# The clamp of a distance matrix moves from VectorE to ScalarE in a two-layer convolution kernel

## The chip, the cores and the metric

The kernel runs on all 8 cores of one Trainium2 chip, the same program on each core, with 16 of the 128 samples per core and no traffic between the cores. The metric is the device time in microseconds (us) of the slowest core.

## The reference, cut to what matters

Each sample is a 1024 x 14 x 14 image, that is 1024 channels of S = 196 pixels. `_gn` is a group norm with 32 groups.

```python
# layer 0, on f = _gn(x) as (B, 1024, 196)
sq = jnp.sum(f * f, axis=1)
G = jnp.einsum('bks,bkt->bst', f, f)
d2 = jnp.maximum(sq[:, :, None] + sq[:, None, :] - 2.0 * G, 0.0)
norm = jnp.where(d2 > 0, jnp.sqrt(jnp.where(d2 > 0, d2, 1.0)), 0.0)
D_ = norm * dist                      # dist: constant 196 x 196
D = D_ / jnp.sum(D_, axis=1).reshape(B, S, 1)
# M = D applied to a constant vector; x = x + M * f
# layer 1, on _gn(x): conv 1x1 1024->256, (y+1)^2, batch norm;
#   conv 3x3 256->256, (y+1)^2, batch norm; conv 1x1 256->1024, (y+1)^2, batch norm
#   x = x + (result + _gn(x))
```

## The kernel before, in words

A core works through its 16 samples in four quads of four. Every matmul operand is split into a high part and a low part (`f_hi_of` on ScalarE, `f_lo_of` on VectorE), and a product is made of high x high, high x low and low x high. Layer 1 is three stages of matmuls on TensorE: `conv1` (lines 1158 and 1163), `conv2` (line 1181, the 3x3 convolution as four transformed rows) and `conv3` (line 1199). `step(q)` runs them for quad q, and in between it runs layer 0 for the four samples of quad q + 1. Before the first step there is a prologue, written out line by line on each engine, which runs layer 0 for samples 0 to 3 alone, splits the weights (ScalarE copies the high parts, lines 531 and 631; GpSimd subtracts for the low parts, line 374, and adds up rows of w2, lines 364 to 369) and derives the batch norm's scales (`batchnorm`, lines 693 to 708, on VectorE).

There is no planner: the order on each engine is the order of the calls. The engines hand over by semaphores, and an engine that waits holds back everything behind the waiting instruction.

The path of one sample n through layer 0 is this. TensorE makes the Gram matrix in `gram(n)` (pixels 0 to 127 against all 196, in `gram_ps`) and `corner(n)` (the last 68 pixels against themselves, in `corner_ps`). VectorE takes the squared norms off the diagonal (`diag_of`, lines 797 and 801). ScalarE copies the high x low product out of PSUM (`copy_hl`, lines 441 and 442). TensorE adds the transposed product and minus half of the squared norm of the column pixel (`add_rows`, lines 1108 to 1115). VectorE then forms the sum in `clamp(n)`: lines 811 and 812 add the copied product to what stands in PSUM, and lines 815 and 816 multiply by two and take the minimum with the squared norm of the row pixel. ScalarE's `root_d(n)` (lines 447 and 448) takes the root of squared norm minus that value. VectorE's `damp` (lines 824 and 826) multiplies with the constant table, TensorE's `sum_rows` (lines 1124 and 1125) and VectorE's `new_m` (lines 832 to 836) form the vector, TensorE's `spread_m` (lines 1099 and 1101, which `add_rows` shares) spreads it over the partitions, ScalarE's `gain_of` (line 465) turns it into a factor, and VectorE's `x1_of` (line 740) multiplies the sample in place. ScalarE's `square_of_x1` (line 457) and two small matmuls (line 1143) give the statistics of the second norm.

Each of the distance operations comes as a pair: one of 128 partitions x 196 elements for the first 128 pixels, one of 68 x 68 for the corner. `d0` and `d1` in SBUF hold the matrix from `clamp` to `sum_rows`.

Two calls around the clamp matter for its order. In a step VectorE runs `clamp(n)`, `rows_of`, `diag_of(n + 1)`, `damp(n)` and so on, and ScalarE runs `copy_hl(n)`, `root_d(n)`, `square2`, `copy_hl(n + 1)`, `square2`, `h2_hi_of`, `root_d(n + 1)`, `center`. In the prologue VectorE runs `clamp(2)`, `x1_of(1)`, `batchnorm()`, `group_var(1, 0)`, `damp(2)`, and later `clamp(3)`, `scale_of(1, 0)`, `damp(3)`; ScalarE runs `gain_of(0)`, `root_var(0, 1)`, `root_d(1)`, `w2_hi_of(0, 0)`, `center(0, 3)`.

Of the kernel before, what the change touches and what calls it, by code (L numbers as in the profile page):

```python
# [5 lines left out]
F32 = mybir.dt.float32  # L6
# [5 lines left out]
P = 128  # L12
# [30 lines left out]
def build(nc, x, weights, bn, identity, consts, out):  # L43
# [6 lines left out]
    with ExitStack() as ctx:  # L50
        def sb(name, shape, dt=F32):
            return ctx.enter_context(nc.sbuf_tensor(name, shape, dt))

        def sem(name):
            return ctx.enter_context(nc.semaphore(name))
# [17 lines left out]
        ones = sb("ones", [P, 1])  # L73
        minus_half_eye = sb("minus_half_eye", [P, P])

        m0 = sb("m0", [P, 2])
        m1 = sb("m1", [S1, 2])
        sq0 = sb("sq0", [P, 2])
        sq1 = sb("sq1", [S1, 2])
        hl0 = sb("hl0", [P, 2, S], F32R)  # L80
# [90 lines left out]
        def corner_of(n):  # L171
            return conv_ps[BANKS - 1] if n == 1 else corner_ps
# [40 lines left out]
        hl_copied = sem("hl_copied")  # L213
        clamp_chain = sem("clamp_chain")
        clamped = sem("clamped")
# [24 lines left out]
        def after(eng, s, value):  # L240

            if value > 0:
                eng.wait_ge(s, value)
# [18 lines left out]
        def _(sp):  # L262
# [7 lines left out]
            for n in range(2):  # L270
# [4 lines left out]
                if n == 0:  # L275
                    sp.dma_start(group_mean, consts[:, S + S1:]).then_inc(group_mean_loaded, 16)
            sp.dma_start(minus_half_eye[:, :], identity).then_inc(eye_loaded, 16)
            sp.dma_start(const[:, 0:S + S1], consts[:, 0:S + S1]).then_inc(const_loaded, 16)
# [137 lines left out]
        def _(act):  # L416
# [21 lines left out]
            def copy_hl(n):  # L438
                act.wait_ge(diag_done, n + 1)
                after(act, clamped, n - 1)  # L440
                nc.scalar.activation(hl0[:, n % 2], gram_ps[n % 2][:, S:2 * S], ACT.Copy)
                nc.scalar.activation(hl1[:, n % 2], corner_of(n)[0:S1, S1:S1 + S], ACT.Copy).then_inc(hl_copied, 1)

            def root_d(n):
                s = n % 2
                act.wait_ge(clamped, n + 1)
                nc.scalar.activation(d0[:, s], d0[:, s], ACT.Sqrt, bias=sq0[:, s:s + 1], scale=-1.0)
                nc.scalar.activation(d1[:, s], d1[:, s], ACT.Sqrt, bias=sq1[:, s:s + 1], scale=-1.0
                                     ).then_inc(rooted, 1)

# [235 lines left out]
        def _(dve):  # L686
# [106 lines left out]
            def diag_of(n):  # L793
                s = n % 2
                dve.wait_ge(gram_done, n + 1)
                after(dve, diag_done, n)
                nc.vector.tensor_tensor_reduce(
                    out=dump0[:, :, :], in0=gram_ps[s][:, 0:2 * S].rearrange("p (a n) -> p a n", a=2)[:, :, 0:P],
                    in1=eye_once_twice[:, :, :].bitcast(F32),
                    scale=1.0, scalar=0.0, op0=ALU.mult, op1=ALU.add, accum_out=sq0[:, s:s + 1])  # L800
                nc.vector.tensor_tensor_reduce(
                    out=dump1[:, :, :], in0=corner_of(n)[0:S1, 0:2 * S].rearrange("p (a n) -> p a n", a=2)[:, :, 0:S1],
                    in1=eye_once_twice[0:S1, :, 0:S1].bitcast(F32),
                    scale=1.0, scalar=0.0, op0=ALU.mult, op1=ALU.add, accum_out=sq1[:, s:s + 1]
                    ).then_inc(diag_done, 1)

            def clamp(n):
                s = n % 2
                dve.wait_ge(hl_copied, n + 1)
                dve.wait_ge(rows_added, n + 1)  # L810
                nc.vector.tensor_tensor(d0[:, s], gram_ps[s][:, 0:S], hl0[:, s].bitcast(F32), ALU.add)
                nc.vector.tensor_tensor(d1[:, s], corner_of(n)[0:S1, 0:S1], hl1[:, s, P:S].bitcast(F32), ALU.add
                                        ).then_inc(clamp_chain, 1)
                dve.wait_ge(clamp_chain, n + 1)
                nc.vector.tensor_scalar(d0[:, s], d0[:, s], 2.0, sq0[:, s:s + 1], ALU.mult, ALU.min)
                nc.vector.tensor_scalar(d1[:, s], d1[:, s], 2.0, sq1[:, s:s + 1], ALU.mult, ALU.min
                                        ).then_inc(clamped, 1)

# [80 lines left out]
            def step(q):  # L899
# [35 lines left out]
                if e:  # L935
                    diag_of(n)
                    stat_pieces(n + 3, range(0, 2))
                    stat_pieces(n + 3, range(2, 4))
                    clamp(n)
                rows_of(q, 0, 0)  # L940
# [4 lines left out]
                if e:  # L945
                    moments_of(b + 2)
                    new_m(n)
                    clamp(n + 1)
                    group_var(0, b + 2)
# [22 lines left out]
                if e:  # L972
                    f_lo_of(1, n)
                    clamp(n + 2)
                    f_lo_of(1, n + 1)
                    diag_of(n + 3)
# [5 lines left out]
                if e:  # L982
                    clamp(n + 3)
                add_last(a, 3)
# [21 lines left out]
            def eyes():  # L1006
                dve.wait_ge(eye_loaded, 16)
                nc.vector.tensor_scalar(eye_once_twice[:, 1], minus_half_eye[:, :], 2.0, None, ALU.mult)
                nc.vector.tensor_copy(eye, minus_half_eye[:, :])
                nc.vector.tensor_scalar(minus_half_eye[:, :], minus_half_eye[:, :], -0.5, None, ALU.mult  # L1010
                                        ).then_inc(eye_done, 1)
# [20 lines left out]
            moments_of(1)  # L1032
            clamp(0)
            diag_of(1)
            damp(0)
            new_m(0)
            group_var(0, 1)
            clamp(1)
            scale_of(0, 1)
# [6 lines left out]
            new_m(1)  # L1046
            clamp(2)
            x1_of(1)
# [4 lines left out]
            center(1, 1)  # L1053
            clamp(3)
            scale_of(1, 0)
# [19 lines left out]
        def _(pe):  # L1075
# [12 lines left out]
            def corner(n):  # L1088
                f = f_room[:, room_of(n // 2), n % 2]
                after(pe, clamped, n if n >= 3 else n - 1)  # L1090
                for c in range(CJ):
                    last = nc.tensor.matmul(corner_of(n)[0:S1, 0:S1 + S], f[:, c, 0, P:S],  # L1092
                                            f[:, c].rearrange("p a n -> p (a n)")[:, P:2 * S],
                                            start=c == 0, stop=False, skip_group_check=True)
                last.then_inc(gram_done, 1)
# [8 lines left out]
            def add_rows(n):  # L1104
# [8 lines left out]
                                 skip_group_check=True)  # L1113
                spread_pixels(n, sq0, sq1, minus_half_eye[:, :], start=False)
                nc.tensor.matmul(corner_of(n)[0:S1, 0:S1], sq1[:, s:s + 1].to_broadcast([S1, S1]),
                                 minus_half_eye[0:S1, 0:S1], start=False, stop=True, skip_group_check=True
                                 ).then_inc(rows_added, 1)
# [254 lines left out]
```

## Time and profile before

| what | value |
| --- | --- |
| two timed runs | 387.93 us and 401.76 us, median 394.85 us |
| profiled execution, device time | 387.89 us |
| its span, slowest core (core 1) | 386.1 us (the 8 cores: 383.9 to 386.1 us) |
| TensorE matmuls busy | 321.8 us (83% of the span) |
| VectorE busy | 311.8 us (81%), 749 instructions |
| ScalarE busy | 237.4 us (61%), 356 instructions |
| GpSimd busy | 188.9 us (49%), 195 instructions |

PE is TensorE's matmuls, PEld its weight loads, DVE is VectorE, ACT is ScalarE, POOL is GpSimd, SP is SyncE. The span runs from the first to the last instruction of the core; 1.8 us of the device time lie around it. The busy share is an average over stages that are limited by different engines, so it has to be read by stretch: the prologue lasts to about 80 us, the steps with layer 0 in them from there to 338 us, and the last step, without layer 0, to the end.

### The profile page before, as it was taken

The numbers are of one execution on the slowest core, as the hardware profiler recorded it, in microseconds if no ns is written. First come the engines' busy times: TensorE is split into PE (matmuls) and PEld (weight loads), VectorE is DVE, ScalarE is ACT, GpSimd is POOL, SyncE is SP. The second block draws the span as 40 slices with busy tenths as digits, with TensorE's granted clock in tenths as the row PEclk, the third lists the DMA queues.
The fourth block names the chain that finished last, engine by engine and source line by source line (L and its number), as shares of the span: only waits on it lengthen the run. The fifth ranks groups of instructions, "written<-read, shape, count | busy, mean of one in ns | idle before, by whom it ended". The sixth has DMA issues, their size and how long they took to land.

```text
span 386.1 us, 5532 instructions; the slowest of 8 cores (383.9 to 386.1 us)
## 1 busy us (share of the span) xinstructions
PE 321.8 (83%) x1904; PEld 314.5 (81%) x1904; DVE 311.8 (81%) x749; ACT 237.4 (61%) x356; POOL 188.9 (49%) x195
## 2 busy tenths in 40 slices
PE   0183463279999989999999899999998999999895
PEld 0173452279999979999999799999997999899895
DVE  2797687688897999999988999899889998453264
ACT  1434545557757895667669957658498675544453
POOL 0065997026995039999000289691002796920000
PEclk9995565569999999999999999999999999999999
DMA  7950004020400002294000013950000044000035
GB/s 180 324 211 1 0 2 166 1 108 3 168 0 2 0 3 83 89 326 172 0 3 0 2 42 126 306 195 2 0 2 1 3 166 169 0 2 0 1 126 208
DMA packets 8812, 30.79 MB, mean 80 GB/s; under 512 B 848, under 2 KB 2256, under 8 KB 8400
## 3 DMA queue, kind: packets, MB, share of 16 engines
q1 hardware_dynamic: 8784, 30.44, 22.4%
q8 instruction: 15, 0.25, 0.2%
q14 instruction: 13, 0.11, 0.1%
HBM read 17.59 MB, written 12.85 MB: 79 GB/s over the span
## 4 chain that ended last, share of the span: by engine, by line
PE 74%; DVE 13%; ACT 7%; issue 2%; DMA 2%; SPq 0%; ACTq 0%; DVEq 0%
PE conv_ps L1181 26%; PE conv_ps L1199 16%; PE conv_ps L1158 10%; PE gram_ps L1085 6%; PE conv_ps L1163 4%; PE corner_ps L1092 4%; ACT f_room L435 3%; DVE f_room L789 3%; PE gram_ps L1099 3%; DMA x_ring<-x 2%; PE gram_ps L1101 2%; DVE pieces L719 1%; DVE f_room L863 1%; ACT h L475 1%; DVE x_ring L740 1%
## 5 line engine op out<-in xcount | busy, mean ns | idle before, releaser
L343 POOL TENSOR_SCALAR x_ring<-x_ring,u_scale,u_shift 128x196 f32<-128x196 f32 x128 | 128.7, 1020 | 13.4 <-DVE f_room L789 13.1
L1181 PE MATMUL conv_ps<-f_room,w 128*128 128x364 f32 (+1 forms) x576 | 104.6, 336 | 3.0 <-DVE f_room L863 3.0
L1181 PEld LDWEIGHTS conv_ps<-f_room,w 128*128 128x128 f32 x576 | 97.8, 188 | 3.5 <-issue 3.5
L1199 PE MATMUL conv_ps<-h_parts,w 128*128 128x392 f32 x384 | 73.5, 344 | 1.4 <-DVE h_parts L888 1.4
L1199 PEld LDWEIGHTS conv_ps<-h_parts,w 128*128 128x128 f32 x384 | 67.8, 188 | 1.8 <-DVE h_parts L888 1.8
L789 DVE SCALAR_TENSOR_TENSOR f_room<-x_ring,scale,f_room 128x1568 fp32r<-128x1568 f32 (+1 forms) x36 | 60.6, 1706 | 4.9 <-ACT f_room L435 4.8
L435 ACT ACTIVATE f_room<-x_ring,scale 128x1568 fp32r<-128x1568 f32 (+1 forms) x36 | 51.2, 1453 | 12.9 <-DVE scale L775 7.6
L330 POOL TENSOR_TENSOR u_scale<-scale,ones 128x2 f32<-128x2 f32 x8 | 9.1, 1142 | 88.5 <-DVE scale L775 88.2
L1158 PE MATMUL conv_ps<-f_room,w 128*128 128x392 f32 x256 | 51.4, 355 | 0.0
L1158 PEld LDWEIGHTS conv_ps<-f_room,w 128*128 128x128 f32 x256 | 48.2, 197 | 0.0
L1085 PE MATMUL gram_ps<-f_room 128*128 128x392 f32 x128 | 30.1, 384 | 18.4 <-DVE f_room L789 17.9
L895 DVE SCALAR_TENSOR_TENSOR x_ring<-z,bn_scale,x_ring 128x392 f32<-128x392 f32 x64 | 38.2, 634 | 7.4 <-ACT z L523 7.4
L1085 PEld LDWEIGHTS gram_ps<-f_room 128*128 128x128 f32 x128 | 25.6, 215 | 20.7 <-issue 20.0
L523 ACT ACTIVATE z<-conv_ps 128x392 f32<-128x392 f32 x64 | 30.2, 492 | 15.0 <-PE conv_ps L1199 14.8
L719 DVE BATCH_NORM_STATS2 pieces<-x_ring 128x6 f32<-128x392 f32 x64 | 31.5, 553 | 8.5 <-DMA x_ring<-x 8.5
L740 DVE CUSTOM_DVE_ANT_1 x_ring<-x_ring,gain 128x1568 f32<-128x1568 f32 x16 | 28.5, 1783 | 3.9 <-ACT gain L465 3.9
L374 POOL TENSOR_TENSOR w<-x_ring,w 128x384 fp32r<-128x384 f32 (+1 forms) x16 | 21.5, 1368 | 20.2 <-ACT w L531 12.7
L457 ACT ACTIVATE f_room<-x_ring 128x1568 fp32r<-128x1568 f32 x16 | 24.2, 1514 | 4.9 <-DVE moments L740 4.9
L1163 PE MATMUL conv_ps<-f_room,w 128*128 128x392 f32 x128 | 25.5, 341 | 0.0
L374 POOL TENSOR_TENSOR w<-z,w 128x384 fp32r<-128x384 f32 (+1 forms) x7 | 10.9, 1585 | 28.1 <-ACT w L631 21.3
L424 ACT ACTIVATE x_ring<-x_ring,neg_mean 128x1568 f32<-128x1568 f32 x15 | 23.9, 1592 | 0.0
L1143 PEld LDWEIGHTS stat_ps<-moments,const 128*128 128x128 f32 x32 | 5.8, 211 | 22.0 <-issue 13.5
(118 smaller groups left out, 491.5 us busy)
## 6 DMA issues: line engine op xcount, KB each, us to landing
x_ring<-x SPq DMA_DIRECT2D x14, 784.0 KB, 7.3
out<-x_ring SPq DMA_DIRECT2D x14, 784.0 KB, 3.7
x_ring<-weights SPq DMA_DIRECT2D x2, 1152.0 KB, 17.2
x_ring<-x SPq DMA_DIRECT2D x4, 392.0 KB, 7.1
out<-x_ring SPq DMA_DIRECT2D x4, 392.0 KB, 2.7
x_ring<-weights SPq DMA_DIRECT2D x1, 1024.0 KB, 5.6
z<-weights SPq DMA_DIRECT2D x1, 768.0 KB, 8.3
h<-weights SPq DMA_DIRECT2D x1, 256.0 KB, 9.9
```

Of the source, the lines that this page charges most:

```text
L343: last = nc.gpsimd.tensor_scalar(at[:, j], at[:, j], u_scale[:, n % 2:n % 2 + 1], u_shift[:, n % 2, j:j + 1], ALU.mult, ALU.add)
L374: last = nc.gpsimd.tensor_tensor(low[:, at], whole[:, at], high[:, at].bitcast(F32), ALU.subtract)
L435: nc.scalar.activation(f_of(n, 0)[:, js], x_ring[:, n // 2 % SLOTS, n % 2, js], ACT.Identity, scale=scale[norm][:, n // 2 % SLOTS, n % 2:n ...
L719: last = nc.vector.bn_stats(pieces[:, s, a, :], row[:, a])
L740: nc.vector.tensor_tensor_reduce(out=at, in0=at, in1=gain[:, s].unsqueeze(1).to_broadcast([P, CJ, S]), scale=1.0, scalar=0.0, op0=ALU.mult ...
L789: nc.vector.scalar_tensor_tensor(f_of(n, 1)[:, js], x_ring[:, slot, s, js], scale[norm][:, slot, s:s + 1], f_of(n, 0)[:, js].bitcast(F32), ...
L895: nc.vector.scalar_tensor_tensor(at, z[:, j % ZB].rearrange("p (s n) -> p s n", s=2), bn_scale[:, BN_LAST + j:BN_LAST + j + 1], at, ALU.mu ...
L1085: nc.tensor.matmul(gram_ps[s][:, 0:2 * S], f[:, c, 0, 0:P], f[:, c].rearrange("p a n -> p (a n)"), start=c == 0, stop=False, skip_group_ch ...
L1158: nc.tensor.matmul(conv_ps[bank][:, 0:2 * S], w1[:, w, j * MID + m * P:j * MID + (m + 1) * P], fb[0][:, :, j], start=(j == 0 and w == 0), ...
L1163: last = nc.tensor.matmul(conv_ps[bank][:, 0:2 * S], w1[:, 0, j * MID + m * P:j * MID + (m + 1) * P], fb[1][:, :, j], start=False, stop=(j ...
L1181: last = nc.tensor.matmul(to, w2[:, w, i, k, dx * MID + m * P:dx * MID + (m + 1) * P], points_of(q, k, f)[:, i, :, GROUP * (left + dx - 1) ...
L1199: last = nc.tensor.matmul(conv_ps[bank][:, 0:2 * S], w3[:, w, (k * CJ + j) * P:(k * CJ + j + 1) * P], h2_parts[:, f, k, 2 * (pair % 2):2 * ...
```

## The change

Half of the squared norm is now what `diag_of` leaves behind (its reduction scales by 0.5), and the matmuls of `add_rows` multiply it with minus the identity instead of minus half the identity. On VectorE `clamp` becomes `half_distances`: one operation per tile subtracts half the row pixel's squared norm from PSUM and adds the copied product. The two operations of lines 815 and 816 are gone, with the wait between. The result is minus half the squared distance. On ScalarE `root_d` now runs Relu with a scale of -2 on both tiles in place, waits for itself, and runs Sqrt on both tiles without a bias or a scale. `copy_hl` and `corner` wait for VectorE's sum (`summed_d`) where they waited for its clamp. The number of matmuls, DMAs and GpSimd operations is the same. The calls of `clamp` in the order of VectorE are replaced one for one, and three `eyes` lines change a name and a factor.

```diff
-        minus_half_eye = sb("minus_half_eye", [P, P])
+        minus_eye = sb("minus_eye", [P, P])
...
-        sq0 = sb("sq0", [P, 2])
-        sq1 = sb("sq1", [S1, 2])
+        half_sq0 = sb("half_sq0", [P, 2])
+        half_sq1 = sb("half_sq1", [S1, 2])
...
-        clamp_chain = sem("clamp_chain")
+        summed_d = sem("summed_d")
...
             def copy_hl(n):
                 act.wait_ge(diag_done, n + 1)
-                after(act, clamped, n - 1)
+                after(act, summed_d, n - 1)
...
             def root_d(n):
                 s = n % 2
+                act.wait_ge(summed_d, n + 1)
+                nc.scalar.activation(d0[:, s], d0[:, s], ACT.Relu, scale=-2.0)
+                nc.scalar.activation(d1[:, s], d1[:, s], ACT.Relu, scale=-2.0).then_inc(clamped, 1)
                 act.wait_ge(clamped, n + 1)
-                nc.scalar.activation(d0[:, s], d0[:, s], ACT.Sqrt, bias=sq0[:, s:s + 1], scale=-1.0)
-                nc.scalar.activation(d1[:, s], d1[:, s], ACT.Sqrt, bias=sq1[:, s:s + 1], scale=-1.0
-                                     ).then_inc(rooted, 1)
+                nc.scalar.activation(d0[:, s], d0[:, s], ACT.Sqrt)
+                nc.scalar.activation(d1[:, s], d1[:, s], ACT.Sqrt).then_inc(rooted, 1)
...
             def diag_of(n):
...
-                    scale=1.0, scalar=0.0, op0=ALU.mult, op1=ALU.add, accum_out=sq0[:, s:s + 1])
+                    scale=0.5, scalar=0.0, op0=ALU.mult, op1=ALU.add, accum_out=half_sq0[:, s:s + 1])
...
-                    scale=1.0, scalar=0.0, op0=ALU.mult, op1=ALU.add, accum_out=sq1[:, s:s + 1]
+                    scale=0.5, scalar=0.0, op0=ALU.mult, op1=ALU.add, accum_out=half_sq1[:, s:s + 1]
...
-            def clamp(n):
+            def half_distances(n):
                 s = n % 2
                 dve.wait_ge(hl_copied, n + 1)
                 dve.wait_ge(rows_added, n + 1)
-                nc.vector.tensor_tensor(d0[:, s], gram_ps[s][:, 0:S], hl0[:, s].bitcast(F32), ALU.add)
-                nc.vector.tensor_tensor(d1[:, s], corner_of(n)[0:S1, 0:S1], hl1[:, s, P:S].bitcast(F32), ALU.add
-                                        ).then_inc(clamp_chain, 1)
-                dve.wait_ge(clamp_chain, n + 1)
-                nc.vector.tensor_scalar(d0[:, s], d0[:, s], 2.0, sq0[:, s:s + 1], ALU.mult, ALU.min)
-                nc.vector.tensor_scalar(d1[:, s], d1[:, s], 2.0, sq1[:, s:s + 1], ALU.mult, ALU.min
-                                        ).then_inc(clamped, 1)
+
+                nc.vector.scalar_tensor_tensor(d0[:, s], gram_ps[s][:, 0:S], half_sq0[:, s:s + 1],
+                                               hl0[:, s].bitcast(F32), ALU.subtract, ALU.add)
+                nc.vector.scalar_tensor_tensor(d1[:, s], corner_of(n)[0:S1, 0:S1], half_sq1[:, s:s + 1],
+                                               hl1[:, s, P:S].bitcast(F32), ALU.subtract, ALU.add
+                                               ).then_inc(summed_d, 1)
...
             def corner(n):
                 f = f_room[:, room_of(n // 2), n % 2]
-                after(pe, clamped, n if n >= 3 else n - 1)
+                after(pe, summed_d, n if n >= 3 else n - 1)
...
-                spread_pixels(n, sq0, sq1, minus_half_eye[:, :], start=False)
-                nc.tensor.matmul(corner_of(n)[0:S1, 0:S1], sq1[:, s:s + 1].to_broadcast([S1, S1]),
-                                 minus_half_eye[0:S1, 0:S1], start=False, stop=True, skip_group_check=True
+                spread_pixels(n, half_sq0, half_sq1, minus_eye[:, :], start=False)
+                nc.tensor.matmul(corner_of(n)[0:S1, 0:S1], half_sq1[:, s:s + 1].to_broadcast([S1, S1]),
+                                 minus_eye[0:S1, 0:S1], start=False, stop=True, skip_group_check=True
                                  ).then_inc(rows_added, 1)
```


## Rows read from the trace of the kernel before

**Rows 1.** busy us by stretch: start:end, length, engines (instructions), TensorE clock, DMA, GB/s

```profile
50.00:80.00 30.00, 12.31 (x56) 10.55 (x56) 23.68 (x55) 16.75 (x27) 14.87 (x13) 0.51 0.14 54
...
180.00:259.00 79.00, 76.73 (x477) 75.58 (x478) 73.39 (x184) 56.27 (x86) 38.25 (x39) 1.00 0.23 83
```

**Rows 2.** waits of PE from 10 to 97 us: total us, times, longest

```profile
PE gram_ps L1085 <- DVE f_room L789: 13.0, 2, 8.2
...
PE gram_ps L1124 <- DVE d L826: 11.1, 3, 5.1
```

**Rows 3.** answers by line: duration ns min/median/max, first and last start

```profile
L811 DVE TENSOR_TENSOR d<-gram_ps,hl x16: 348/361/363, 27.3 to 307.2; 128x196 f32<-128x196 f32 x16
...
L815 DVE TENSOR_SCALAR d<-d,sq x16: 321/324/830, 27.8 to 307.7; 128x196 f32<-128x196 f32 x16
...
L816 DVE TENSOR_SCALAR d<-d,sq x16: 245/249/996, 28.3 to 307.9; 68x68 f32<-68x68 f32 x16
```

**Rows 4.** instruction groups by form: count, busy us, mean ns, idle before and releaser

```profile
L881 DVE TENSOR_TENSOR z<-z,conv_ps 128x392 f32<-128x392 f32 x16 | 8.9, 558 | 6.2 <-PE conv_ps L1181 6.1
...
L874 DVE SCALAR_TENSOR_TENSOR z<-conv_ps,z 128x392 f32<-128x392 f32 x8 | 4.5, 561 | 4.2 <-PE conv_ps L1181 4.2
...
L895 DVE SCALAR_TENSOR_TENSOR x_ring<-z,bn_scale,x_ring 128x392 f32<-128x392 f32 x64 | 38.2, 634 | 7.4 <-ACT z L523 7.4
...
L514 ACT ACTIVATE h_parts<-z 128x392 fp32r<-128x392 f32 x8 | 4.1, 522 | 0.1
...
L419 ACT ACTIVATE std<-var 128x2 f32<-128x2 f32 x16 | 3.1, 193 | 24.7 <-DVE var L759 24.7
...
L448 ACT ACTIVATE d<-d,sq 68x68 f32<-68x68 f32 x16 | 5.4, 337 | 0.0
...
L419 ACT ACT_TABLE_LOAD x1 | 1.3, 1283 | 0.7 <-PEq L1363 0.7
```

**Rows 5.** timeline, sample 0: start us, us, engine and line, what, count, idle before

```profile
27.80 0.59 DVE L815 TENSOR_SCALAR d<-d,sq 128x196 f32<-128x196 f32 x1
...
28.31 0.98 DVE L816 TENSOR_SCALAR d<-d,sq 68x68 f32<-68x68 f32 x1
...
29.20 0.99 POOL L367 TENSOR_TENSOR z<-x_ring 128x384 f32<-128x384 f32 x1
...
29.32 0.46 ACT L447 ACTIVATE d<-d,sq 128x196 f32<-128x196 f32 x1 [4.50 <-DVE d L816]
...
30.17 1.20 DVE L824 CUSTOM_DVE_ANT_0 d<-d,const 128x196 f32<-128x196 f32 x1 [0.32 <-ACT d L448]
```

**Rows 6.** timeline, sample 1

```profile
36.06 0.45 ACT L447 ACTIVATE d<-d,sq 128x196 f32<-128x196 f32 x1
...
41.24 4.96 DVE L789 SCALAR_TENSOR_TENSOR f_room<-x_ring,scale,f_room 128x1568 fp32r<-128x1568 f32 x2 [1.01 <-ACT f_room L435]
```

**Rows 7.** timeline, sample 2

```profile
51.08 0.42 ACT L465 ACTIVATE gain<-gram_ps,scale 128x196 f32<-128x196 f32 x1 [0.26 <-PE gram_ps L1101]
...
52.80 5.52 POOL L374 TENSOR_TENSOR w<-x_ring,w 128x384 fp32r<-128x384 f32 x4
...
52.81 1.78 DVE L740 CUSTOM_DVE_ANT_1 x_ring<-x_ring,gain 128x1568 f32<-128x1568 f32 x1
...
58.38 0.17 DVE L704 TENSOR_TENSOR bn_scale<-bn_in,bn_std 128x12 f32<-128x12 f32 x1
```

**Rows 8.** timeline, sample 3

```profile
63.56 3.87 POOL L374 TENSOR_TENSOR w<-x_ring,w 128x384 fp32r<-128x384 f32 x4
...
67.76 0.35 DVE L824 CUSTOM_DVE_ANT_0 d<-d,const 128x196 f32<-128x196 f32 x1
```

**Rows 9.** timeline, a middle step

```profile
202.47 0.34 ACT L448 ACTIVATE d<-d,sq 68x68 f32<-68x68 f32 x1
...
203.33 0.36 DVE L824 CUSTOM_DVE_ANT_0 d<-d,const 128x196 f32<-128x196 f32 x1
...
216.88 1.67 PE L1085 MATMUL gram_ps<-f_room 128*128 128x392 f32 x8 [1.63 <-DVE f_room L789]
```

More of the change, by code:

```diff
@@ L276, in _ @@
                     sp.dma_start(group_mean, consts[:, S + S1:]).then_inc(group_mean_loaded, 16)
-            sp.dma_start(minus_half_eye[:, :], identity).then_inc(eye_loaded, 16)
+            sp.dma_start(minus_eye[:, :], identity).then_inc(eye_loaded, 16)
             sp.dma_start(const[:, 0:S + S1], consts[:, 0:S + S1]).then_inc(const_loaded, 16)
@@ L938, in step @@
                     stat_pieces(n + 3, range(2, 4))
-                    clamp(n)
+                    half_distances(n)
                 rows_of(q, 0, 0)
@@ L947, in step @@
                     new_m(n)
-                    clamp(n + 1)
+                    half_distances(n + 1)
                     group_var(0, b + 2)
@@ L973, in step @@
                     f_lo_of(1, n)
-                    clamp(n + 2)
+                    half_distances(n + 2)
                     f_lo_of(1, n + 1)
@@ L982, in step @@
                 if e:
-                    clamp(n + 3)
+                    half_distances(n + 3)
                 add_last(a, 3)
@@ L1007, in eyes @@
                 dve.wait_ge(eye_loaded, 16)
-                nc.vector.tensor_scalar(eye_once_twice[:, 1], minus_half_eye[:, :], 2.0, None, ALU.mult)
-                nc.vector.tensor_copy(eye, minus_half_eye[:, :])
-                nc.vector.tensor_scalar(minus_half_eye[:, :], minus_half_eye[:, :], -0.5, None, ALU.mult
+                nc.vector.tensor_scalar(eye_once_twice[:, 1], minus_eye[:, :], 2.0, None, ALU.mult)
+                nc.vector.tensor_copy(eye, minus_eye[:, :])
+                nc.vector.tensor_scalar(minus_eye[:, :], minus_eye[:, :], -1.0, None, ALU.mult
                                         ).then_inc(eye_done, 1)
@@ L1032, in _ @@
             moments_of(1)
-            clamp(0)
+            half_distances(0)
             diag_of(1)
@@ L1037, in _ @@
             group_var(0, 1)
-            clamp(1)
+            half_distances(1)
             scale_of(0, 1)
@@ L1046, in _ @@
             new_m(1)
-            clamp(2)
+            half_distances(2)
             x1_of(1)
@@ L1053, in _ @@
             center(1, 1)
-            clamp(3)
+            half_distances(3)
             scale_of(1, 0)
```

## Prediction

> **What bounds the kernel now.** I read the busy time by stretch first. In a row of that view the engines stand as matmuls, weight loads, VectorE, ScalarE, GpSimd. In a middle step of 79.0 us TensorE's matmuls are busy 76.73 us and VectorE 73.39 us; from 50 to 80 us TensorE has only 12.31 of 30 us, VectorE 23.68 and ScalarE 16.75 [rows 1]. So the steps belong to TensorE, with VectorE close behind it, and the prologue belongs to the chain of one sample through VectorE and ScalarE. The waits of TensorE say the same: in the prologue it waited 13.0 us for VectorE's low parts of f and 11.1 us for the damped distances [rows 2], while a middle step shows one such wait of 1.63 us [rows 9]. A gain on the distance path can reach the end only through the prologue, since everything later follows on TensorE's heels. The third view is the answers by line: the two operations to be removed last 324 and 249 ns as a rule but up to 830 and 996 ns, while line 811, which reads PSUM, stays within 348 to 363 ns [rows 3]. The timeline shows when they are long: while GpSimd runs tensor operations of its own. In sample 0 they took 0.59 and 0.98 us, the second ending at 29.29 us, just after GpSimd went on to its next operation at 29.20 us [rows 5]. In that stretch VectorE gets one such operation per operation of GpSimd.
>
> **VectorE's side.** Per sample, lines 815 and 816 go: 0.324 + 0.249 = 0.57 us undisturbed [rows 3], 1.57 us in sample 0 [rows 5]. Lines 811 and 812 become scalar_tensor_tensor. With a constant in place of a pointer that form costs what a tensor_tensor costs from PSUM (561 against 558 ns for 392 columns), with a pointer, on SBUF, 634 ns [rows 4]. Between +0 and +0.08 us each I take +0.06, so the new pair ends 0.12 us later than the old sums did. They read PSUM, so I expect them to stay out of GpSimd's way like line 811.
>
> **ScalarE's side.** Two instructions become four. An activation without pointers costs 193 ns for 2 columns and 522 ns for 392 [rows 4], so (522 - 193) / 390 = 0.84 ns a column: 0.36 us for 196 and 0.25 us for 68. Two pairs are 1.21 us. The old pair, whose bias is a pointer, is 0.46 + 0.34 = 0.79 us [rows 4, 5]. That is +0.42 us on ScalarE for each sample, 6.7 us over 16; if the Relu should cost what the old root costs, it is +0.79. The new wait of root_d for its own Relu holds the queue for the length that this sum already has. Halving inside `diag_of` and minus the identity cost nothing: the same instructions with other constants. The earlier releases of `copy_hl` and `corner` (by the sum, not the clamp) meet no wait worth counting. No DMA and no queue of SyncE or GpSimd is touched, but GpSimd's start times shift with ScalarE's copies of weights.
>
> **The sum, sample by sample in the prologue.**
> - Sample 0: the sums would end at 27.80 + 0.12 = 27.92 us and ScalarE start at 27.95 instead of 29.32, 1.37 us earlier; with +0.42 on ScalarE the damping starts 0.95 us earlier than 30.17 [rows 5]. That lies right at GpSimd's boundary at 29.20 us. Behind it the gain is 0.95; ahead of it the damping avoids one more whole operation of GpSimd (0.99 us long) and the gain is 1.9. I take 0.95. `diag_of(1)`, which ran meanwhile, just moves forward.
> - Sample 1: its clamp is hidden behind ScalarE, whose root began at 36.06 us after the gain of sample 0. The added 0.42 us pushes the weight copy and the high part of sample 2, but its low part waits for GpSimd anyway (two took 4.96 us) [rows 6]. Bounds 0 and 0.42; I take 0.15 lost.
> - Sample 2: `x1_of(1)` stands behind the clamp and began at 52.81 us, its gain being ready at 51.08 + 0.42 = 51.50 us, so it can start up to 1.3 us earlier. But the small `batchnorm()` operations behind it are let through one per GpSimd operation, until GpSimd's block ends at 52.80 + 5.52 = 58.32 us, and line 704 came right after, at 58.38 [rows 7]. Started earlier, the chain only puts one more of its members into that block. Bounds 0 and 1.3 gained; I take 0.2, the length of the one member with its handover.
> - Sample 3: the same shape. GpSimd's block runs from 63.56 to 67.43 us and the damping began at 67.76 [rows 8]. With the clamp gone the `scale_of` operations fill its slots. Bounds 0 and 1.1; I take 0.3, what lay behind the block.
>
> **The steps.** Twelve samples lose 0.57 us on VectorE and gain 0.42 us on ScalarE, beside matmuls that don't wait for either. The tight place is the second sample of a step: its root ended at 202.81 us and VectorE took the result at 203.33 [rows 9], so 0.52 us of cover against 0.42. Behind it ScalarE's next items (a centering, two gains) come later by up to 0.42, and the one exposed wait of TensorE in the step, 1.63 us, is on VectorE soon after [rows 9]. Bounds 0 and 0.42 for each of three steps; most of it is met by VectorE's idle moments, and I take 0.07, so 0.2 in all.
>
> Sum: -0.95 + 0.15 - 0.2 - 0.3 + 0.2 = -1.1 us. The profiled execution took 387.89 us, its span 386.1 us and 1.8 us around it; so the forecast is **386.8 us**. The median of the two runs shown, 394.85 us, lies 7 us above it only because one of them took 401.76 us; the other, 387.93 us, agrees with the profiled one.
>
> **The rivals.**
> - *The whole relief arrives.* If the damping of sample 0 slips ahead of GpSimd's boundary (-1.9) and samples 2 and 3 keep their bounds (-1.3 and -1.1), the sum is -4.3 and the time 383.6 us. For it speaks that VectorE is the busiest engine from 50 to 80 us; against it, that GpSimd's blocks end when they end [rows 7, 8].
> - *Nothing measurable.* Each gain is swallowed by the next GpSimd slot or by ScalarE's added time: 387.4 to 388.4 us.
> - *Slower: ScalarE becomes late.* In the first half of a step `root_d(n + 1)`, `center`, `first_point` and the two gains stand in one queue. If the added time is over the cover of 0.52 us [rows 9], VectorE's damping and x1 wait for it and hand the delay to the matmuls; it decides once the four activations take more than 1.31 us together. With the prologue's gain lost too, two samples in each of three steps cost 6 x 0.42 = 2.5 us, 390.4 us; all twelve cost 5.0, 392.9 us. Against it: ScalarE has 56.27 of 79.0 us busy [rows 1]. The Trainium skill, "ScalarE: Activation LUTs", section "Rules for kernel authors", says the same from its side: relu, max and min belong on VectorE and not on ScalarE. By that rule this change moves the clamp to the wrong engine, and the time would be this rival's; the trace speaks against the rule only where GpSimd runs beside VectorE, as there the removed pair took 1.57 us [rows 5] against the 0.61 us worked out for a Relu pair.
> - *Relu needs a table of its own.* The trace has one table load of 1.28 us for Sqrt, Copy, Square and Identity together [rows 4]. Two loads a sample would be 32 x 1.28 = 41 us, 429 us if none hides. The Trainium skill, same page, section "Table sets: the hidden batching unit", has relu in every set, by which nothing would be loaded; no row here shows a Relu.
>
> **Chances.** Forecast 0.57 (its own range 386.0 to 387.4), whole relief 0.11, nothing 0.15, ScalarE late 0.13 (0.10 near 390, 0.03 beyond), table loads 0.02, and 0.02 for anything else. The range 383.5 to 391.0 holds all but the tails of the slower case, the loads and the rest. The 2% bounds, about what a measurement of this kernel can tell from no change, are 380.1 and 395.7 us. No case but the loads and a fraction of the rest crosses them: faster 0.02, same 0.94, slower 0.04.
>
> **What would show it.** In the changed profile: one table load still; the new VectorE pair near 0.42 and 0.28 us with no long member in the prologue; four activations near 0.36 and 0.25 us; sample 0's damping about 1 us earlier, `x1_of(1)` earlier by more than the end of `batchnorm()`; the first conv1 matmul 1.2 to 1.5 us earlier; the middle step still 79 us. The prediction is wrong if the new pair is also stretched beside GpSimd, if the middle step grows by over 0.4 us, or if conv1 starts over 2.5 us earlier.

## The result, and the profile after

The changed kernel took 385.0 to 385.6 us, against 387.6 to 388.3 us for the kernel before; the ratio is 0.9936 with a 95% interval of 0.9923 to 0.9949, so it is 2.5 us or 0.64% faster. The forecast was 386.8 us, 1.1 us faster. The sign held, and the time lies in the range; the size was under half of what was measured.

Some executions take longer, mostly by 10 to 17 us, at a lower TensorE clock on one die or both; they are left out of these figures and of all ratios (but not of the median of 394.85 us shown before the change), and the group of relu_again has only such executions and so no ratio.

The profiled execution took 386.36 us, a little over the timed ones; its core 0 was last. Its spans by core (the columns are the span and the mean granted clock):

```profile
core 0: 384.6 us, clock 0.945
core 1: 382.6 us, clock 0.935
core 2: 382.3 us, clock 0.936
core 3: 383.2 us, clock 0.946
```

Cores 0 and 3 will matter: they are later than cores 1 and 2. The groups of the new instructions, on core 0 (count, busy us, mean ns, idle before and its releaser), answer to [rows 3, 4]:

```profile
L814 DVE SCALAR_TENSOR_TENSOR d<-gram_ps,half_sq,hl 128x196 f32<-128x196 f32 x16 | 6.7, 420 | 5.5 <-PE corner_ps L1116 5.4
...
L450 ACT ACTIVATE d<-d 128x196 f32<-128x196 f32 x16 | 5.9, 369 | 0.5
L447 ACT ACTIVATE d<-d 128x196 f32<-128x196 f32 x16 | 5.8, 363 | 16.4 <-DVE d L816 16.4
...
L448 ACT ACTIVATE d<-d 68x68 f32<-68x68 f32 x16 | 3.9, 246 | 0.0
L451 ACT ACTIVATE d<-d 68x68 f32<-68x68 f32 x16 | 3.9, 246 | 0.0
L419 ACT ACT_TABLE_LOAD x1 | 1.3, 1283 | 0.7 <-PEq L1364 0.7
```

The prices of the single instructions came out as worked out: 420 ns for the merged sum (forecast 0.42 us), 363 to 369 ns and 246 ns for the activations (0.36 and 0.25), and still one table load. The last fits the Trainium skill, "ScalarE: Activation LUTs", section "Table sets: the hidden batching unit", by which relu is in every set. The stretches of the same core, to hold against [rows 1]:

```profile
50.00:80.00 30.00, 10.84 (x52) 9.62 (x53) 24.27 (x53) 15.82 (x28) 15.32 (x15) 0.59 0.15 54
180.00:259.00 79.00, 76.36 (x477) 75.36 (x476) 71.77 (x176) 57.24 (x94) 37.90 (x39) 1.00 0.23 82
```

In the middle stretch of 79 us VectorE has 1.6 us less to do and ScalarE 1.0 us more, while TensorE's matmuls are about as dense as before (76.36 and 76.73 us). So the gain is not in the steps.

To compare runs I give each event as its time after the start of the core's first Gram matmul, because that start itself moves by over a microsecond with the arrival of the first samples (17.4 to 18.9 us over the cores of the kernel before). Each figure below is the median of the eight cores, worked out from their timelines: the start of sample 0's damping (line 824 before), of its row sums (line 1124), of the damping of samples 2 and 3, of the first conv1 matmul, and the end of the span. The ratio is to the kernel before in the runs of the same group.

| kernel | damping 0 | row sums 0 | damping 2 | damping 3 | conv1 | end | ratio (95%) |
| --- | --- | --- | --- | --- | --- | --- | --- |
| before | 11.33 | 13.60 | 40.76 | 48.90 | 60.98 | 367.12 | |
| changed | 10.28 | 11.73 | 38.84 | 46.57 | 58.65 | 364.46 | 0.9936 (0.9923 to 0.9949) |
| new_first | 10.70 | 12.63 | 39.76 | 47.49 | 59.56 | 366.31 | 0.9959 (0.9945 to 0.9974) |
| new_later | 11.34 | 13.61 | 40.79 | 48.93 | 61.01 | 367.06 | 0.9998 (0.9988 to 1.0007) |
| merge_only | 11.15 | 12.66 | 39.86 | 48.01 | 60.09 | 366.54 | 0.9978 (0.9968 to 0.9988) |
| relu_only | 10.36 | 12.64 | 39.77 | 47.51 | 59.59 | 366.36 | 0.9962 (0.9948 to 0.9976) |
| d0_late | 10.55 | 12.64 | 39.77 | 47.50 | 59.58 | 365.71 | 0.9963 (0.9948 to 0.9977) |
| pool_off_before | 10.32 | 10.97 | 40.03 | 48.18 | 60.26 | 366.93 | one run |
| pool_off_after | 10.29 | 11.17 | 39.38 | 47.12 | 59.19 | 365.84 | one run |
| bn_moved | 10.28 | 11.73 | 37.67 | 45.41 | 57.48 | 363.76 | 0.9924 (0.9907 to 0.9941) |

Read across the first two lines, the gain arises at sample 0 (1.87 us at the row sums), and 2.33 us of it are there at conv1. And the row sums of sample 0 take only a few values over all kernels with GpSimd beside them: 11.7, 12.6 to 12.7 and 13.6 us. They are steps of 0.9 us, close to the time of one GpSimd operation (0.99 us long, one starting every 0.95 us).

The timeline of the changed kernel shows one such step. Its edge, the moment at which GpSimd starts its next operation, is called the boundary below. On core 1 (columns: start us, us, engine, line, operation):

```profile
18.08 2.95 PE L1086 MATMUL gram_ps<-f_room 128*128 128x392 f32 x8 [4.79 <-DVE f_room L791]
...
27.97 0.24 ACT L451 ACTIVATE d<-d 68x68 f32<-68x68 f32 x1
...
28.36 0.36 DVE L825 CUSTOM_DVE_ANT_0 d<-d,const 128x196 f32<-128x196 f32 x1 [0.68 <-ACT d L451]
28.41 1.16 POOL L367 TENSOR_TENSOR z<-x_ring 128x384 f32<-128x384 f32 x1
...
28.87 0.79 DVE L827 TENSOR_TENSOR d<-d,const 68x68 f32<-68x68 f32 x1
...
29.80 0.36 PE L1125 MATMUL gram_ps<-ones,d 128*68 128x1 f32 x2 [2.79 <-DVE d L827]
```

and on core 0 of the same execution:

```profile
18.67 2.95 PE L1086 MATMUL gram_ps<-f_room 128*128 128x392 f32 x8 [4.80 <-DVE f_room L791]
...
28.88 0.24 ACT L451 ACTIVATE d<-d 68x68 f32<-68x68 f32 x1
29.02 0.99 POOL L367 TENSOR_TENSOR z<-x_ring 128x384 f32<-128x384 f32 x1
29.27 0.96 DVE L825 CUSTOM_DVE_ANT_0 d<-d,const 128x196 f32<-128x196 f32 x1 [0.69 <-ACT d L451]
...
31.32 0.25 PE L1125 MATMUL gram_ps<-ones,d 128*68 128x1 f32 x2 [3.70 <-DVE d L827]
```

On core 1 the damping starts 0.05 us before GpSimd's next operation and runs in 0.36 us; it is GpSimd that is late, its operation growing from 0.99 to 1.16 us. On core 0 it starts 0.25 us after it and takes 0.96 us, most of it waiting. The row sums follow 11.72 us after the first Gram matmul on core 1 and 12.65 us on core 0: a lag of 0.3 us has become 0.9. Six cores of the eight were ahead of the boundary, and cores 0 and 3 behind it.

### The profile page after: what moved, and what is told of

It reads as the page before. It is cut to its first block, busy times and chain, and to the rows that moved or that the text cites. A ratio compares the mean times of both kernels' runs of the same rounds, so it can differ in the third digit from the quotient of the medians.

```text
span 384.6 us, 5532 instructions; the slowest of 8 cores (381.3 to 384.6 us)
## 1 busy us (share of the span) xinstructions
PE 318.9 (83%) x1904; PEld 312.6 (81%) x1904; DVE 306.0 (80%) x717; ACT 242.5 (63%) x388; POOL 187.1 (49%) x195
## 4 chain that ended last, share of the span: by engine, by line
PE 75%; DVE 12%; ACT 7%; issue 2%; DMA 2%; SPq 1%; ACTq 0%; DVEq 0%
PE conv_ps L1182 26%; PE conv_ps L1200 16%; PE conv_ps L1159 10%; PE gram_ps L1086 7%; PE conv_ps L1164 4%; PE corner_ps L1093 4%; PE gram_ps L1100 3%; ACT f_room L435 3%; DVE f_room L791 3%; DMA x_ring<-x 2%; PE gram_ps L1102 2%; DVE x_ring L742 1%; DVE f_room L864 1%; ACT h L477 1%; DVE z L855 1%
## 5 line engine op out<-in xcount | busy, mean ns | idle before, releaser
L330 POOL TENSOR_TENSOR u_scale<-scale,ones 128x2 f32<-128x2 f32 x8 | 8.1, 1017 | 88.8 <-DVE scale L777 88.5
L742 DVE CUSTOM_DVE_ANT_1 x_ring<-x_ring,gain 128x1568 f32<-128x1568 f32 x16 | 29.5, 1841 | 4.3 <-ACT gain L467 4.3
L374 POOL TENSOR_TENSOR w<-x_ring,w 128x384 fp32r<-128x384 f32 (+1 forms) x16 | 19.8, 1270 | 19.9 <-ACT w L533 12.3
```

The costliest lines, as they stand in the source:

```text
L374: last = nc.gpsimd.tensor_tensor(low[:, at], whole[:, at], high[:, at].bitcast(F32), ALU.subtract)
L742: nc.vector.tensor_tensor_reduce(out=at, in0=at, in1=gain[:, s].unsqueeze(1).to_broadcast([P, CJ, S]), scale=1.0, scalar=0.0, op0=ALU.mult ...
```

## The experiments

**new_first and new_later: which half of the kernel earns it.** Both forms stand in one kernel, chosen by sample; the norm's scale and the identity's factor follow the form.

```diff
+        def is_new(n):
+            return n < 4          # new_first; n >= 4 in new_later
```

> The new form for samples 0 to 3 (prologue) and the old form for samples 4 to 15 (steps). Theory: the whole gain is made in the prologue, so this kernel is 2.3 us faster than the kernel before (ratio 0.994), the first conv1 matmul starts 2.3 us earlier after the first gram matmul (58.7 us against 61.0) and the steps take what they took. Rival: a part of the gain comes from VectorE's relief in the steps; then this kernel gains 1.9 us or less, and the other mix gains the rest.

> The old form for samples 0 to 3 and the new form for samples 4 to 15. Theory: no change, ratio 1.000 within 0.001, as the matmuls of the steps wait for neither engine. Rival of relief in the steps: 0.3 us or more faster (0.999). Rival of a late ScalarE: slower by up to 2.5 us (1.006).

new_later, with the new form only in the steps, is at 0.9998 (0.9988 to 1.0007): the steps gain nothing and lose nothing that can be measured. new_first has the gain, 1.6 us, and not the 2.3 expected: its damping 0 starts at 10.70 us, behind the boundary on all cores, and the row sums at 12.63. Its one added identity is a VectorE operation early in the prologue, but that is not what moved it: on six cores the root of sample 0 ends 10.13 to 10.15 us after the first Gram matmul, as on the six early cores of the changed kernel, and on all eight the damping starts 0.56 us behind the root's end instead of 0.15. What held VectorE there stays open. So where the gain is made is settled, and its size depends on which side of GpSimd's boundary the damping falls.

**merge_only: the merge without the move.** ScalarE takes one root of -2 times the clamped value.

```diff
+                dve.wait_ge(summed_d, n + 1)
+                nc.vector.tensor_scalar(d0[:, s], d0[:, s], 0.0, None, ALU.min)
+                nc.vector.tensor_scalar(d1[:, s], d1[:, s], 0.0, None, ALU.min).then_inc(clamped, 1)
...
-                nc.scalar.activation(d0[:, s], d0[:, s], ACT.Relu, scale=-2.0)
-                nc.scalar.activation(d1[:, s], d1[:, s], ACT.Relu, scale=-2.0).then_inc(clamped, 1)
...
+                nc.scalar.activation(d0[:, s], d0[:, s], ACT.Sqrt, scale=-2.0)
+                nc.scalar.activation(d1[:, s], d1[:, s], ACT.Sqrt, scale=-2.0).then_inc(rooted, 1)
```

> VectorE merges the subtraction with the sum, but the clamp stays on VectorE as a minimum with zero, and ScalarE takes one root with a scale of -2 and no bias pointer. VectorE has four operations as before, ScalarE two, each about 0.1 us shorter. Theory (place of the damping of sample 0 beside GpSimd's boundaries decides): the damping starts some 0.2 us earlier than 11.33 us after the first gram matmul, which puts it just ahead of the boundary at 11.31, and the row sums of sample 0 come about 0.9 us earlier; samples 2 and 3 keep their clamps and gain little; 1 us faster in all (0.997). Rival (what counts is the two operations taken off VectorE): 0.2 us or less (0.9995). Rival (the merge is what gains): 2.3 us (0.994).

It came out as the boundary theory had it: the damping moved by only 0.18 us, from 11.33 to 11.15, and the row sums by 0.94. VectorE has as many operations as before, yet the kernel is 0.9 us faster. The rest of the prologue keeps those 0.89 us and adds nothing.

**relu_only: the move without the merge.** VectorE keeps the plain sum; the Relu takes the full squared norm as its bias.

```diff
-                nc.vector.tensor_scalar(d0[:, s], d0[:, s], 2.0, sq0[:, s:s + 1], ALU.mult, ALU.min)
...
+                nc.scalar.activation(d0[:, s], d0[:, s], ACT.Relu, bias=sq0[:, s:s + 1], scale=-2.0)
```

> The clamp moves to ScalarE as a Relu with the full squared norm as bias pointer; VectorE keeps its plain sum. Theory: this is nearly the changed kernel, but the damping of sample 0 starts 0.05 to 0.1 us later than its 10.28 us after the first gram matmul and so behind GpSimd's boundary at 10.33; the row sums of sample 0 then start at 12.6 us, not 11.7, and conv1 at 59.1 us, not 58.7: 1.9 us faster than before (0.995). Rival (no such boundary): conv1 shifts by the added 0.1 us alone.

A damping that starts at 10.36 instead of 10.28 us puts the row sums at 12.64 instead of 11.73: 0.08 us in, 0.91 us out. At conv1 it stands at 59.59 us, later than the 59.1 expected. The move alone already earns 1.39 us at conv1, where it is on the later side of the boundary.

**d0_late: push the changed kernel over the boundary.**

```diff
                 act.wait_ge(summed_d, n + 1)
+                if n == 0:
+                    act.wait_ge(hl_copied, 1)
+                    nc.scalar.activation(late[:, :], hl0[:, 0].bitcast(F32), ACT.Copy)
```

> The changed kernel with one more ScalarE copy (128x196, about 0.28 us in sequence) ahead of the Relu of sample 0 alone; its output is not used. Theory of GpSimd's boundary: the damping of sample 0 moves from 10.28 to 10.56 us after the first gram matmul, behind the boundary at 10.33; its row sums move by 0.9 us (11.7 to 12.6), three times the delay, and conv1 by 0.4 us (58.65 to 59.1), as on two cores of the changed kernel's profile. Ratio to before 0.995. Rival (plain arithmetic): row sums and conv1 move by 0.28 us.

On core 3 (columns as above):

```profile
17.40 2.95 PE L1090 MATMUL gram_ps<-f_room 128*128 128x392 f32 x8 [4.80 <-DVE f_room L795]
...
27.74 0.99 POOL L368 TENSOR_TENSOR z<-x_ring 128x384 f32<-128x384 f32 x1
27.95 1.00 DVE L829 CUSTOM_DVE_ANT_0 d<-d,const 128x196 f32<-128x196 f32 x1 [0.95 <-ACT d L455]
...
28.88 1.01 DVE L831 TENSOR_TENSOR d<-d,const 68x68 f32<-68x68 f32 x1
```

0.27 us of delay cost 0.91 us at the row sums, as expected, and both parts of the damping now take a whole GpSimd operation each. At conv1 it cost 0.93 us and not the 0.4 that the two late cores of the changed kernel had suggested. The traces show what differs. On late core 0 of the changed kernel TensorE's granted clock was 0.92 from 30 to 32 us, against 0.50 on core 1, and the row-sum matmuls above took 0.25 instead of 0.36 us; the first copy of w2 (ScalarE) came 0.6 us late where it was 0.9 in d0_late, and the eight corner matmuls of sample 2 took 1.18 us, against 1.97 on core 1 and 1.96 on all cores of d0_late. So the boundary is worth between 0.4 and 0.9 us at the end of the prologue, the lower value on cores where the clock was up at these two places; the timed difference from the changed kernel's ratio is 1.0 us.

**pool_off_before and pool_off_after: GpSimd kept away from sample 0.**

```diff
             w1_lo_of()
+            pool.wait_ge(damped, 1)
             w2_sums_of(0)
```

> The kernel before, with GpSimd waiting for the damped distances of sample 0 before it adds up the w2 rows; so it is idle beside sample 0's clamp and damping. Theory: all the length of those VectorE operations beyond 0.32, 0.25, 0.35 and 0.22 us is GpSimd's doing, so the damping starts 10.3 us after the first gram matmul (11.3 with GpSimd) and the row sums at 11.0 (13.6). What comes later is delayed, since the weight sums are late.

> The changed kernel with the same wait of GpSimd. Theory: without GpSimd the change brings nothing at sample 0: the two operations saved are 0.57 us, the merged pair costs 0.12 and ScalarE 0.37 more, so the damping starts at 10.3 us and the row sums at 11.0, within 0.1 us of the kernel before with the same wait. Rival (the shorter VectorE chain is a gain in itself): row sums 0.4 us or more ahead of it.

The kernel before with that wait, core 1:

```profile
27.00 0.32 DVE L816 TENSOR_SCALAR d<-d,sq 128x196 f32<-128x196 f32 x1
27.24 0.24 DVE L817 TENSOR_SCALAR d<-d,sq 68x68 f32<-68x68 f32 x1
...
28.36 0.36 DVE L825 CUSTOM_DVE_ANT_0 d<-d,const 128x196 f32<-128x196 f32 x1 [0.32 <-ACT d L449]
```

Against [rows 5], 0.59, 0.98 and 1.20 us have become 0.32, 0.24 and 0.36. Without GpSimd beside it the old form starts sample 0's damping at 10.32 us and the new one at 10.29, and the row sums stand at 10.97 and 11.17. The change by itself brings nothing at sample 0; it is 0.2 us behind there, a little more than the 0.1 expected. So its 1.87 us there come from turns with GpSimd that are no longer taken: 1.05 us ahead of the damping, where the two operations stood, and 0.82 us in the damping itself. Later samples still take turns with GpSimd in both kernels, and at conv1 the changed form is 1.07 us ahead (59.19 and 60.26). Against the same kernel without the wait, the old form keeps 0.72 us of its gain at conv1 and the new one is 0.54 us later, as GpSimd's sums are late.

**bn_moved: the small operations out of GpSimd's block.**

```diff
             x1_of(1)
-            batchnorm()
             group_var(1, 0)
...
             new_m(2)
+            batchnorm()
             x1_of(2)
```

> The changed kernel with the batch norm's eight small VectorE operations moved from sample 2's place, beside GpSimd's block, to the idle time of VectorE after new_m(2), when GpSimd has nothing to do. Theory (the chain of sample 2 is held by one small operation per GpSimd operation): the second norm's group_var of samples 0 and 1 starts once its sums are there, its last operation ends with GpSimd's block near 38.1 us after the first gram matmul instead of 39.0, and conv1 starts 0.9 us earlier than in the changed kernel (57.8 us): ratio to before 0.991. Rival (GpSimd's block sets the end whatever is in it): 0.2 us or less.

In the new place, on core 0, the first two and the last of the eight, and what follows them:

```profile
64.29 0.21 DVE L695 RECIPROCAL bn_std<-bn_std 128x12 f32<-128x12 f32 x1
64.54 0.17 DVE L697 TENSOR_TENSOR bn_scale<-bn_in,bn_std 128x12 f32<-128x12 f32 x1
...
65.78 0.17 DVE L710 TENSOR_TENSOR bn_shift<-bn_in,bn_shift 128x12 f32<-128x12 f32 x1
66.04 1.79 DVE L742 CUSTOM_DVE_ANT_1 x_ring<-x_ring,gain 128x1568 f32<-128x1568 f32 x1
```

Where the changed kernel had four or five of them at 0.70 to 0.94 us each beside GpSimd, none is over 0.21 us here, and `x1_of` starts with hardly a gap. Damping 2 starts 1.17 us earlier than in the changed kernel and conv1 too. The theory for sample 2 holds, and the kernel is 0.9924 of the one before (0.9907 to 0.9941). bn_third stood beside the changed kernel in a later group:

> Batch norm's small operations moved: 1.1 us under the changed kernel of the same group, ratio to before 0.991 to 0.992.

> The changed kernel, beside the next three. Ratio to before 0.9936 as measured first, 2.5 us.

The moved kernel has 0.9932 of the time before (0.9899 to 0.9965), with times of 384.83 and 385.61 us; the changed kernel has a single time in this group, 385.24 us, which lies between them, and no ratio. Their traces differ by 1.01 us at conv1 (57.65 and 58.66) and by 1.04 us at the end (363.87 and 364.91). So it is faster than the kernel before, and about 1 us ahead of the changed one by the traces of both pairs; timed against each other that is not shown.

**relu_again and relu_four: how much more ScalarE can carry in the steps.** A Relu pair that changes no value is put in again, for samples 4 to 15.

```diff
+                for i in range(1 if n >= 4 else 0):       # 3 in relu_four
+                    nc.scalar.activation(d0[:, s], d0[:, s], ACT.Relu)
+                    nc.scalar.activation(d1[:, s], d1[:, s], ACT.Relu).then_inc(clamped_again, 1)
+                    act.wait_ge(clamped_again, (n - 4) + i + 1)       # 3 * (n - 4) + i + 1 in relu_four
```

> The changed kernel once more, to stand beside the other three of this group. Ratio to before 0.9936 if most cores get the damping of sample 0 ahead of GpSimd's boundary, 0.996 if the slowest is always one that misses it.

> The kernel with the batch norm's small operations moved, beside the changed kernel of the same group: 1.1 us faster than it (its first conv1 matmul came 57.5 us after the first gram matmul against 58.65), ratio to before 0.991 to 0.992.

> The changed kernel with a second Relu pair, which changes no value, for samples 4 to 15: 0.5 to 0.55 us more on ScalarE for each of the 12 samples. Rival of the prediction (ScalarE late once the four activations take more than 1.31 us): they take 1.6 us now, so each step is 0.3 to 0.8 us longer, 1 to 2.5 us in all over the changed kernel. Theory after the first runs (steps have more cover than that): under 0.3 us in all.

> The changed kernel with three more Relu pairs, which change no value, for samples 4 to 15: about 1.6 us more on ScalarE for each of the 12 samples, 19 us in all. Whatever cover the steps have for the second samples must show its end here: each step longer by 1 us or more, 3 to 8 us in all over the changed kernel. If the steps are still the same, ScalarE's time is free there.

The kernels of this group are only compared with each other: the kernel before 402.04 us, changed 399.06, bn_again 397.93, relu_again 401.07, relu_four 416.02 (medians). bn_again is 1.1 us under the changed kernel, as expected. On cores 0 to 3 (granted clock 0.90 to 0.92) the time from one step's first conv1 matmul to the next one's is 80.2 to 80.3 us in the changed kernel, 81.0 to 81.1 in relu_again and 84.3 to 84.8 in relu_four (second to third step). So ScalarE's time is not free in the steps: 0.5 us more in each of the four samples costs 0.8 us a step, and 2.0 us in all by the medians, where the rival had 1 to 2.5 and the theory under 0.3: the theory fell. relu_four is 17.0 us over the changed kernel, far more than the 3 to 8 expected. The next two were to say where:

```diff
+        AGAIN = [5, 9, 13]        # again_second; samples 4 to 15 without these in again_others
```

> The second Relu pair only for samples 5, 9 and 13, the second sample of each step, where the prediction saw 0.52 us of cover. Theory: this is where ScalarE's time comes to an end, so most of the 0.7 us a step that the pair cost when it stood in all four samples is here: 1 to 2 us over the changed kernel. Rival: the queue is late elsewhere too, and this one costs 0.5 us or less.

> The second Relu pair for the nine other samples of the steps. Theory: 0.5 us or less over the changed kernel. Rival: 1 us or more, as the matmuls' new waits with the pair everywhere were for copy_hl and damp, which also stand behind the first, third and fourth samples.

From the first conv1 matmul to the end it is 306.25 us in changed_third, 307.24 in again_second and 308.52 in again_others: 1.0 us for three second samples, 2.3 us for the nine others. These are single executions, and the same stretch took 305.81 us in the first profile of the changed kernel; steadier is the time from one step's first conv1 matmul to the next one's, 79.1, 79.4 and 79.9 us (second to third step). For each sample that has the extra pair the cost is nearly the same, 0.3 us. again_others timed at 0.9998 of the kernel before (0.9965 to 1.003), at 387.25 to 388.52 us, so the extra pair in these nine gives the whole gain back; again_second has a single time, 386.55 us, and no ratio. The expectation for again_second is at its lower end, and that for again_others fell; its rival stood. The chain of waits of again_others (core 4, a middle step; start us, us, what) shows the first sample of the step in it:

```profile
190.29 1.42 PE gram_ps L1093 x8
194.38 0.37 ACT d L457
194.89 0.81 ACT z L512
195.75 0.61 issue
198.24 3.17 PE conv_ps L1189 x18
```

Neither the changed kernel's chain nor that of the kernel before has ScalarE between these matmuls.

## Why the prediction was right or wrong, point by point

**The step that failed is the sum for sample 0.** The prediction priced the start of the damping well (0.95 us earlier; measured 1.05), saw that this lies on GpSimd's boundary, gave both outcomes as 0.95 and 1.9 us, and took 0.95. Measured at the row sums were 1.87 us on six cores and 0.96 on two. That choice hung on 0.05 us; it is worth 0.9 us at the row sums, and by the runs 0.4 to 0.9 of the 1.4 us missing in the end. new_first, d0_late and relu_only (the last without the merge) stand on the other side of the boundary, and they measured 1.4 to 1.6 us.

**On that other side the sum for conv1 was nearly right, by errors that cancel.** Without the steps it was 0.95 - 0.15 + 0.2 + 0.3 = 1.3 us, and those three kernels have 1.4. Sample 0 gave 0.97, sample 1 took back more than I said, and samples 2 and 3 gave more; that the three came out within 0.1 us together is luck. The sizes in the changed kernel:
- Sample 1: the loss is 0.37 us in the changed kernel (the row sums 1.88 us early, the first copy of w2 1.51 us), the whole of the added ScalarE time, and I took 0.15. That GpSimd would hide the rest was wrong: the low part of sample 2 was as late as the copy.
- Sample 2: 0.41 us (from 1.51 to 1.92), I took 0.2. Half of the mechanism was right: the chain ends with GpSimd's block, and with the small operations out of it another 1.17 us comes free in bn_moved. But no further member went into the block on five of the six early cores (four of 0.70 to 0.94 us, as before). The block itself came earlier: its last operation ended 39.47 us after the first Gram matmul before and 37.54 us in the changed kernel (core 1), 1.93 us.
- Sample 3: 0.41 us (from 1.92 to 2.33), I took 0.3. The `scale_of` operations took the place of the clamp beside GpSimd, three of them at 0.9 us each.

**The steps.** I charged 0.2 us to them; new_later shows no change, within 0.1%. The profiles' own difference after conv1, 0.3 us in favour of the changed kernel, is not borne out by that run, and two profiles of the changed kernel differ by 0.4 us there. The rule for when ScalarE becomes late is not contradicted in size and was wrong in place. The four activations of the change, 1.2 us by their durations, cost nothing; six, 1.8 us, cost 0.8 us a step; the bound named was 1.31, and nothing between was tried. But I had put the tight place at the second sample, and the extra pair cost about as much at each of the others.

**The rivals.** The larger gain (383.6 us) was right in its first part and wrong in that samples 2 and 3 would keep their bounds. No change, a late ScalarE and table loads did not come about. The Trainium skill's rule that relu belongs on VectorE ("ScalarE: Activation LUTs", section "Rules for kernel authors") does not decide here: merge_only, which keeps the clamp on VectorE, is slower (0.9978) than the change (0.9936) in separate groups, and slower than relu_only (0.9962) in the same one. The cause is GpSimd beside VectorE as far as sample 0 shows: with GpSimd away, the kernel before and the changed one are level within 0.2 us there.

**What would show it.** The instruction prices, the single table load and the middle step (79.0 us from one step's first conv1 matmul to the next one's before, 79.1 after) were as listed. Sample 0's damping came 1.05 us earlier where about 1 was named. `x1_of(1)` gained more (2.70 us) than the end of `batchnorm()` (1.92). The first conv1 matmul was 2.33 us earlier, outside the 1.2 to 1.5 named for it.

## What to carry to other kernels

Where VectorE and GpSimd both work on tiles in SBUF, count VectorE's operations in such a stretch rather than their time: each one, even of twelve columns (0.92 us instead of 0.17), may wait out a whole GpSimd operation, and taking one out of the stretch is worth that much only if what follows doesn't fall into the same block. A start time that lies within a tenth of a microsecond of such a boundary is a price with two values, and the likelier error is to forecast one of them; look at the start on every core, and give the two outcomes as cases of their own. Small operations that nothing waits for belong where the other engine is idle.

## What the runs showed that I had not expected

The taking of turns goes both ways and follows who starts first: the same damping took 0.36 us when it began 0.05 us ahead of GpSimd, and 0.96 us when it began 0.25 us behind it. The Trainium skill, "SBUF — State Buffer", section "Who interferes with whom", states this as an exclusive lock between the two engines, held for a whole instruction; the rows above agree, and line 814, which reads one operand from PSUM, took 407 to 423 ns in all 16 samples of core 0, with GpSimd beside it or not.

Late in the prologue TensorE's granted clock adds a second pair of outcomes. In d0_late the same matmuls of sample 2 and 1 ran on core 3 in 0.47 and 0.44 us:

```profile
47.91 0.47 PE L1104 MATMUL gram_ps<-minus_eye,half_sq 128*128 128x128 f32 x2
...
48.51 0.44 PE L1104 MATMUL gram_ps<-eye_once_twice,m 128*128 128x128 f32 x2
```

and in 0.77 and 0.73 us on core 1, where the granted clock was 0.50 from 39.66 to 52.66 us, against 0.63 in the same 13 us of core 3 (1.2 GHz being 0.5):

```profile
48.40 0.77 PE L1104 MATMUL gram_ps<-minus_eye,half_sq 128*128 128x128 f32 x2
...
49.52 0.73 PE L1104 MATMUL gram_ps<-eye_once_twice,m 128*128 128x128 f32 x2
```

There `x1_of(1)` starts 33.42 us after the first Gram matmul instead of 32.22; of these 1.2 us, 0.17 are left at conv1, because GpSimd's block behind it sets the end. Why the clock was at one level on the one core and at both on the other is not settled.
